# DLRM tower: 16 of 32 units per chunk turned instead of 8, and gathers paced by the products

**Trace summary.** How to read it: one execution, slowest core, us unless ns; L and a number is a source line. 1 busy time by engine, 2 the same in 40 slices (tenths; PEclk the granted TensorE clock), 3 DMA queues, 4 the chain that set the end, 5 groups by cost and what they waited for, 6 DMA issues and landing times.

```text
span 249.3 us, 8768 instructions
## 1 busy us (share of the span) xinstructions
PE 221.1 (89%) x3476; PEld 179.1 (72%) x3476; DVE 156.5 (63%) x188; ACT 139.7 (56%) x1054; POOL 121.1 (49%) x132
## 2 busy tenths in 40 slices
PE   0158896999969997999999999999999999999984
PEld 0046664677748874988789778897898889878883
DVE  0024557297682787375797886549878883688921
ACT  2000629446980079657793297875960998549001
POOL 4777777777777777777777777700000000000000
PEclk9999998699997999999999999999999999999999
DMA  6777879811111111111111111100000000000000
GB/s 183 242 240 206 247 230 314 287 29 32 28 27 29 29 30 26 29 29 27 29 29 30 28 30 30 25 11 3 3 3 3 4 1 4 3 3 3 3 0 0
DMA packets 7593, 15.63 MB, mean 63 GB/s; under 512 B 2817, under 2 KB 3073, under 8 KB 7426
## 3 DMA queue, kind: packets, MB, share of 16 engines
q1 hardware_dynamic: 3458, 10.89, 13.3%
q0 software_dynamic: 4096, 4.20, 8.2%
HBM read 15.08 MB, written 0.00 MB: 60 GB/s over the span
## 4 chain that ended last, share of the span: by engine, by line
PE 81%; issue 5%; DVE 4%; ACT 4%; DMA 3%; POOL 2%; DVEq 0%
PE pu L435 37%; PE pz L452 17%; PE pu L427 12%; PE pt L459 5%; PE pt L404 5%; ACT turned L256 3%; PE pt L471 3%; DVE prod L345 2%; DMA emb<-in_tbl,idx 2%; POOL emb L237 2%; DVE turned L331 2%; PE pu L459 1%; PE pt L481 1%; ACT eT L247 1%; DMA idx<-in_ids 1%
## 5 line engine op out<-in xcount | busy, mean ns | idle before, releaser
L345 DVE TENSOR_TENSOR prod<-pu,eT 128x1024 f32<-128x1024 f32 (+3 forms) x128 | 111.9, 916 | 77.0 <-PE pu L435 76.7
L237 POOL DMA_INDIRECT emb<-in_tbl,idx x128 | 120.9, 945 | 41.1 <-issue 38.7
L256 ACT ACTIVATE turned<-turned 128x64 f32<-128x64 f32 x496 | 118.8, 245 | 15.8 <-DVE turned L331 15.3
L435 PEld LDWEIGHTS pu<-eT,ws 64*128 64x128 f32 x1536 | 97.1, 196 | 20.9 <-issue 17.8
L435 PE MATMUL pu<-eT,ws 64*128 64x128 f32 x1536 | 106.7, 288 | 5.4 <-issue 3.2
L256 ACT ACTIVATION_READ_ACCUMULATOR turned<-turned 128x1 f32 x496 | 94.5, 191 | 0.0
L452 PE MATMUL pz<-prod,select 128*32 128x128 f32 x1536 | 49.0, 282 | 0.0
L452 PEld LDWEIGHTS pz<-prod,select 128*32 128x32 f32 x1536 | 42.3, 113 | 9.0 <-DVE prod L345 5.5
L247 ACT COPY eT<-pt 128x128 f32<-128x128 f32 (+2 forms) x32 | 11.7, 366 | 59.5 <-PE pt L404 59.5
L331 DVE TENSOR_TENSOR turned<-pu,emb 128x1024 f32<-128x1024 f32 x32 | 38.9, 1215 | 4.9 <-PE pu L427 4.5
L427 PE MATMUL pu<-ws,eT 64*128 64x512 f32 x128 | 36.0, 639 | 1.8 <-issue 1.5
(11 more groups left out here) (22 smaller groups left out, 19.7 us busy)
## 6 DMA issues: line engine op xcount, KB each, us to landing
ws<-in_w SPq DMA_DIRECT2D x16, 512.0 KB, 4.1
emb<-in_tbl,idx POOLq DMA_INDIRECT x128, 2.5
w1s<-in_w SPq DMA_DIRECT2D x1, 1024.0 KB
zT<-in_dense SPq DMA_DIRECT2D x1, 768.0 KB, 7.6
w2s<-in_w SPq DMA_DIRECT2D x1, 512.0 KB
idx<-in_ids SPq DMA_DIRECT2D x1, 64.0 KB, 1.8
identity<-in_ident SPq DMA_DIRECT2D x1, 64.0 KB, 1.9
w3s<-in_w SPq DMA_DIRECT2D x1, 1.0 KB
```

What stands on the lines that cost most here:

```text
L237: nc.gpsimd.indirect_dma_start(out=emb[:, c, x, :], out_offset=None, in_=tables[x], in_offset=bass.IndirectOffsetOnAxis(ap=idx[:, c, x:x + ...
L256: i = nc.scalar.activation(t, t, ACT.Copy, accum_out=zB[:, b // NT % 2, b % NT * 16 + v:b % NT * 16 + v + 1])
L345: nc.vector.tensor_tensor(p[:, banks, slots, :], u[:, banks, slots, :], e, ALU.mult).then_inc(mult_done, 1)
L435: i = nc.tensor.matmul(pu[:, t % UR, bank, slot, :], ws[rows, u, slot, :], eT[rows, k, cols(c)], start=True, stop=True)
```

**Old kernel.**

| what | value |
|---|---|
| median of 3 runs | 250.74 us (250.37 to 251.12) |
| profiled execution | 251.44 us; its span 249.3 us |
| TensorE busy | 221.1 us (89%) |
| TensorE weight loads | 179.1 us (72%), beside the matmuls |
| VectorE busy | 156.5 us (63%) |
| ScalarE busy | 139.7 us (56%) |
| GpSimd busy | 121.1 us (49%), all gathers |

**Task.**

```python
e = stack([tbl_f[ids[:, f]] for f in range(32)], axis=1)      # 512 x 32 x 64
p, q = e[:, ids_x, :], e[:, ids_y, :]                         # 496 pairs (i < j)
z = einsum('bpj,bpj->bp', einsum('bpi,pij->bpj', p, w), q)    # 512 x 496
h = concatenate([z, dense_ctx], axis=1)                       # 512 x 512
h = maximum(h @ W_top1 + b_top1, 0)                           # 512
h = maximum(h @ W_top2 + b_top2, 0)                           # 256
y = h @ W_top3                                                # 1
```

**Modification.** Sixteen units per chunk are turned instead of eight, so the sums over partitions fill two tiles of 128 rows instead of three, and the turned ones fill two instead of one. The row sums of the turned units are shared: 32 units by ScalarE, 21 by VectorE (one reduction each, at listed steps), and 11 units of the last chunk by GpSimd (six halving additions each). ScalarE takes its row sums four steps after the products instead of one. From the second chunk on GpSimd waits, before each gather, for one more unit's products of the chunk before. The transposes of chunks 0, 2 and 3 are put further ahead of their use, those of chunk 1 are done in groups of four pairs, the places of the three layers move, layer 1 is done in two halves, and the sums of four units follow three steps after the last of them instead of two.

```diff
-TURNED = [3, 6, 9, 12, 16, 20, 23, 26]
+TURNED = [2, 3, 4, 6, 9, 10, 11, 12, 15, 16, 19, 20, 21, 23, 24, 28]
 SUMMED = [u for u in range(NU) if u not in TURNED]
-ZA = 3
+ZA = 2
-BY_VECTOR = [(), (), (), (7,)]
+BY_VECTOR = [{0: 3, 4: 10, 5: 10, 7: 14, 10: 19, 12: 25, 13: 29}, {2: 6, 4: 9, 6: 12, 7: 17, 10: 19, 12: 22}, {1: 6, 4: 9, 5: 11, 8: 16, 10: 20, 12: 23, 14: 27}, {0: 4}]
+BY_POOL = (2, 3, 4, 6, 7, 8, 9, 10, 11, 12, 15)
+ROWS_LATE = 4
-GROUPS = [(0, k, 1) for k in range(KP)] + [(1, k, 2) for k in range(0, KP, 2)]
-GROUPS += [(c, k, 4) for c in range(2, BCH) for k in range(0, KP, 4)]
+XN = [1, 4, 4, 4]
+GROUPS = [(0, k, 1) for k in range(KP)] + [(c, k, XN[c]) for c in range(1, BCH) for k in range(0, KP, XN[c])]
-AHEAD = [1, 3, 4, 4]
-MLP_AT = {"z": 8, "l1": 12, "l2": 16, "l3": 19}
+AHEAD = [4, 3, 9, 9]
+MLP_AT = {'z': 4, 'l1a': 7, 'l1b': 12, 'l2': 17, 'l3': 24}
-SUMS = {min(NS, step_a(SB * i + SB - 1) + 2): i for i in range(BCH * NA // SB)}
+SUMS_LATE = 3
+SUMS = {min(NS, step_a(SB * i + SB - 1) + SUMS_LATE): i for i in range(BCH * NA // SB)}
...
             for c in range(BCH):
                 for x in range(FIELDS):
+                    if c:
+                        pool.wait_ge(u_ready, (c - 1) * NU + x + 1)
                     nc.gpsimd.indirect_dma_start(
...
+            for b in range(last * NT, BCH * NT):
+                if row_summer(b) == "pool":
+                    pool.wait_ge(mult_done, mults(step_b(b)))
+                    pool.wait_ge(zt_ready, last - 1)
+                    halves = rows_done(b - 1, "pool") * 5
+                    t = turned[:, b % RB, :, :]
+                    for i in range(5):
+                        n = EMB >> i + 1
+                        if i:
+                            pool.wait_ge(halved, halves + i)
+                        nc.gpsimd.tensor_tensor(t[:, :, 0:n], t[:, :, 0:n], t[:, :, n:2 * n], ALU.add).then_inc(halved, 1)
+                    pool.wait_ge(halved, halves + 5)
+                    z = zB[:, last % 2, b % NT * 16:b % NT * 16 + 16]
+                    nc.gpsimd.tensor_tensor(z, t[:, :, 0], t[:, :, 1], ALU.add).then_inc(rows_pool, 1)
...
-            for t in range(-1, NS):
-                for user in TURNS[t]:
+            for t in range(-1, NS + ROWS_LATE):
+                for user in TURNS.get(t, ()):
                     through_pt(*user)
                 for b in range(BCH * NT):
-                    if step_b(b) == t - 1 and not by_dve(b):
+                    if step_b(b) == t - ROWS_LATE and row_summer(b) == "act":
                         row_sums(b)
...
                 multiply(t)
                 for b in range(BCH * NT):
-                    if step_b(b) == t - 1 and by_dve(b):
+                    if row_summer(b) == "dve" and t == b // NT * NU + BY_VECTOR[b // NT][b % NT]:
                         row_sums(b)
```

More of the change, by code:

```diff
@@ L45 @@
 ZCH = 4
-ZA = 3
+ZA = 2
 ZU = NA // ZA
 Z_ORDER = [z for z in range(ZCH) if z != ZA - 1] + [ZA - 1]
-assert NU == 32 and NT == 8 and all(UNITS[u][0] == "four" for u in TURNED)
+assert NU == 32 and NT == 16 and all(UNITS[u][0] == "four" for u in TURNED)
 assert ZCH * P == FIELDS * (FIELDS - 1) // 2 + DENSE
-BY_VECTOR = [(), (), (), (7,)]
+BY_VECTOR = [{0: 3, 4: 10, 5: 10, 7: 14, 10: 19, 12: 25, 13: 29}, {2: 6, 4: 9, 6: 12, 7: 17, 10: 19, 12: 22}, {1: 6, 4: 9, 5: 11, 8: 16, 10: 20, 12: 23, 14: 27}, {0: 4}]
+BY_POOL = (2, 3, 4, 6, 7, 8, 9, 10, 11, 12, 15)
 def step_a(a):
@@ L62, in step_b, with row_summer, rows_done @@
     return b // NT * NU + TURNED[b % NT]
[L65 to L71, removed]
+def row_summer(b):
+    if b // NT == BCH - 1 and b % NT in BY_POOL:
+        return "pool"
+    return "dve" if b % NT in BY_VECTOR[b // NT] else "act"
+def rows_done(b, engine):
+    return sum(row_summer(v) == engine for v in range(b + 1))
 def slot_of(u, bank, slot):
@@ L111, in first @@
     return c * NU + next(u for u in range(NU) if any(k in slot_of(u, b, s)[:2] for b in range(2) for s in range(4)))
-GROUPS = [(0, k, 1) for k in range(KP)] + [(1, k, 2) for k in range(0, KP, 2)]
-GROUPS += [(c, k, 4) for c in range(2, BCH) for k in range(0, KP, 4)]
+XN = [1, 4, 4, 4]
+GROUPS = [(0, k, 1) for k in range(KP)] + [(c, k, XN[c]) for c in range(1, BCH) for k in range(0, KP, XN[c])]
 NG = len(GROUPS)
-AHEAD = [1, 3, 4, 4]
-MLP_AT = {"z": 8, "l1": 12, "l2": 16, "l3": 19}
+AHEAD = [4, 3, 9, 9]
+MLP_AT = {'z': 4, 'l1a': 7, 'l1b': 12, 'l2': 17, 'l3': 24}
 USERS = [(max(-1, first(c, k) - AHEAD[c]), "x", g) for g, (c, k, _) in enumerate(GROUPS)]
-USERS += [((c + 1) * NU + at, what, c) for c in range(BCH) for what, at in MLP_AT.items()]
+USERS += [((c + 1) * NU + at, what, c) for c in range(BCH) for what, at in MLP_AT.items()
+          if c < BCH - 1 or what != "l1b"]
 USERS.sort(key=lambda v: (min(v[0], NS), v[1] != "x", v[0], v[2]))
@@ L179, in dlrm_tower @@
         rows_dve = sem("rows_by_vector")
+        halved = sem("halved_by_gpsimd")
+        rows_pool = sem("rows_by_gpsimd")
         u_ready = sem("u_ready")
@@ L261, in copy_z, with layer1 @@
                 nc.scalar.copy(zT[:, ZA:ZCH, cols(c)], pt[:, 0:ZCH - ZA, :]).then_inc(pt_read, 1)
-            def layer1(c):
-                act.wait_ge(h1_ready, c + 1)
+            def layer1(c, half):
+                act.wait_ge(h1_ready, 2 * c + half + 1)
                 act.wait_ge(s_mlp, 16 * 5)
@@ L268, in layer1 @@
                     act.wait_ge(h2_ready, c)
-                for n in range(N1):
-                    if not by_vector(c, n, N1):
-                        i = nc.scalar.activation(h1[:, n, :], l1_out(c, n), ACT.Relu, bias=b1s[:, n:n + 1])
+                for n in range(2 * half, 2 * half + 2):
+                    i = nc.scalar.activation(h1[:, n, :], l1_out(c, n), ACT.Relu, bias=b1s[:, n:n + 1])
                 i.then_inc(pt_read, 1)
@@ L291, in through_pt @@
                     copy_z(v)
-                elif what == "l1":
-                    layer1(v)
+                elif what == "l1a":
+                    layer1(v, 0)
+                elif what == "l1b":
+                    layer1(v, 1)
                 elif what == "l2":
@@ L297, in through_pt @@
                     layer3(v)
-            for t in range(-1, NS):
-                for user in TURNS[t]:
+            for t in range(-1, NS + ROWS_LATE):
+                for user in TURNS.get(t, ()):
                     through_pt(*user)
                 for b in range(BCH * NT):
-                    if step_b(b) == t - 1 and not by_dve(b):
+                    if step_b(b) == t - ROWS_LATE and row_summer(b) == "act":
                         row_sums(b)
             copy_z(last)
-            layer1(last)
+            layer1(last, 0)
             layer2(last)
@@ L324, in multiply @@
                     if b >= RB:
-                        dve.wait_ge(rows_act, rows_done(b - RB, False))
-                        dve.wait_ge(rows_dve, rows_done(b - RB, True))
+                        dve.wait_ge(rows_act, rows_done(b - RB, "act"))
+                        dve.wait_ge(rows_dve, rows_done(b - RB, "dve"))
+                        if rows_done(b - RB, "pool"):
+                            dve.wait_ge(rows_pool, rows_done(b - RB, "pool"))
                     for f in range(m, m + 4):
@@ L382, in _ @@
             z_rows(last, ZA - 1, ZA)
-            dve.wait_ge(h1_ready, BCH)
+            dve.wait_ge(h1_ready, 2 * BCH)
             for n in range(N1 // 2, N1):
@@ L409, in transpose_z @@
                 pt_free("z", c)
-                pe.wait_ge(rows_act, rows_done(c * NT + NT - 1, False))
-                pe.wait_ge(rows_dve, rows_done(c * NT + NT - 1, True))
+                pe.wait_ge(rows_act, rows_done(c * NT + NT - 1, "act"))
+                pe.wait_ge(rows_dve, rows_done(c * NT + NT - 1, "dve"))
+                if c == last:
+                    pe.wait_ge(rows_pool, rows_done(c * NT + NT - 1, "pool"))
                 for i in range(ZCH - ZA):
@@ L454, in sums, with layer1 @@
                 mm.then_inc(sum_done, 1)
-            def layer1(c, zs):
-                for n in range(N1):
+            def layer1(c, ns, zs):
+                for n in ns:
                     for z in zs:
                         i = nc.tensor.matmul(l1_out(c, n), w1s[:, z, n * P:(n + 1) * P], zT[:, z, cols(c)],
-                                             start=(z == 0), stop=(z == ZA - 1))
-                if z == ZA - 1:
-                    i.then_inc(h1_ready, 1)
+                                             start=(z == Z_ORDER[0]), stop=(z == Z_ORDER[-1]))
+                    if z == Z_ORDER[-1] and n % 2:
+                        i.then_inc(h1_ready, 1)
             def layer2(c):
@@ L469, in layer2 @@
                         else:
-                            pe.wait_ge(pt_read, PLACE["l1", c] + 1)
+                            pe.wait_ge(pt_read, PLACE["l1a" if i < 2 else "l1b", c] + 1)
                         mm = nc.tensor.matmul(l2_out(c, n), w2s[:, i, n * P:(n + 1) * P], h1[:, i, :],
@@ L488, in through_pt @@
```

(15 more changed lines are left out.)

**Estimate beforehand.** The prediction took TensorE to bound the kernel once the first chunk is through. It summed 250.7 minus 2, 2, 3 and 3, plus 1.5 for chunk 0, to near 242 us, range 235 to 248.

**After the run.** The edit saved 8.1% of the run time.

| | before | after |
|---|---|---|
| median of 10 runs | 251.36 us (250.37 to 253.02) | 231.36 us (230.25 to 231.99) |
| ratio | | 0.9189, 95% interval 0.9161 to 0.9217 |
| span of the profiled execution | 249.3 us | 230.5 us |

The kernel is 20 us faster; 242 us were forecast, with 235 to 248 as the range, so the gain was more than twice what was expected. The page of the kernel after: busy time by engine, then the 40 slices of 5.8 us.

What follows compares the result with a forecast made beforehand.

Steps and rivals of the forecast that it cites:

- the step that failed: Chunk 0: first product about 6 us later, fewer sums and waits give back 4 to 5 us, loss 1 to 2 us.
- the late start: Chunk 0: transposes four steps ahead put the first product behind twelve gathers instead of six, about 6 us later.
- 16.3 us of row sums from TensorE: Whole kernel: 32 units leave TensorE's summed kind at 0.51 us each, 16.3 us in all, 4.1 us per chunk.
- VectorE would be level with TensorE: Chunks 1 and 2: VectorE at 49 to 50 us, TensorE about 50; imperfect overlap makes 51.5 us each.
- the forecast limit by VectorE: Chunks 0 to 2: 21 reductions add nearly all of 24 us, bringing VectorE to 49 to 50 us per chunk.
- 4 us a unit: Chunk 3: GpSimd's eleven units must fit into 50 us, which allows 4 us each, over three times a VectorE pass.
- the way to slower that was feared: Chunk 3: GpSimd takes 6 us a unit, last transpose comes 20 us late, 258 us; slower had chance 0.11.
- 10 were forecast: Chunks 1 to 3: gains of 2, 2 and 3 us, plus 3 us of chunk 1's copy waits removed.

**Why the prediction was wrong.**

The time fell by 20 us, for two causes of about 12 and 8 us. The larger one was missed. With the new order of the work but only eight units turned the kernel took 239.2 us beside 250.8 us for the kernel before: 11.5 us, by the order alone. Turning sixteen units instead of eight gave the other 8 us, down to 231.4 us. And it gives them only in the new order: with sixteen turned units and the old order the kernel took 270.1 us, 19 us more than before.

**Chunk 0 was the step that failed.** The prediction said that its start would slip by some 6 us, that fewer sums and waits would return 4 to 5 us, and that 1 to 2 us would be lost. The start did slip, from 15.1 to 20.7 us. (Six more gathers, 1.24 us apart, would make 7.4 us, not 6; 5.5 were measured.) But from the first product to step 32 (the first product of chunk 1) chunk 0 took 50.7 us instead of 65.7. The prediction charged the earlier transposes with the late start. Of the 4 to 5 us that it gave back, 4.1 were fewer sums, so the waits of chunk 0 stood in it with next to nothing, and it followed none of them back to its cause. In the kernel before, the 16 row sums of a turned unit, 3.93 us, came one step after the product, and three times ahead of a short copy (0.25 to 0.35 us) that TensorE's next work needed. TensorE stood 1.70, 1.00 and 2.06 us for them. With the shorter waits, nearly all of them from a transpose to its copy, that made 8.7 us of idle TensorE in chunk 0. The page "Perfetto Trace Analysis" of the Trainium skill, section "Tensor Engine Instruction (MATMUL, LD_WEIGHTS)", says of ScalarE that it is a strict FIFO. The traces agree: with the transposes of chunk 0 put back to one step ahead, a transpose done at 36.0 us was copied only at 41.15, behind two units' row sums.

**More was lost in slow matmuls than in waits.** With eight turned units in the new order, the same matmuls of chunk 0 kept TensorE busy for 48.4 us instead of 57.0. The granted clock of that stretch was 1.00 instead of 0.92. So of the 16.5 us that the order took from this stretch, 7.9 were idle time and 8.6 slow matmuls; 5.7 us of the later start stand against them. The slow matmuls have two parts. The first 89 kept TensorE busy for 14.1 us in the kernel before and 10.4 in the new order: in both, sixteen took 2.08 us at first and 1.16 or less from about 30 us on, so the kernel that began 5.7 us earlier did more of them slowly, and at step 7 it was no longer ahead. The other 4.8 us lie between 31.3 us and step 32, where the three waits are. Between 38.4 and 52.0 us of the kernel before, with its waits of 1.70 and 1.00 us, the granted clock was 0.75, part of the time at 1.2 GHz instead of 2.4. The page "TensorE: Matmul & The Clock Gate" of the Trainium skill, section "What's actually happening", says that the throttled state is the default and activity releases it. The traces agree: the first matmuls of each kernel take about twice as long (2.08 us for sixteen against 1.16 or less), and so do some of those behind the waits (2.08 us for four of a turned unit against 1.13 or less).

**Neither half of the order does it alone.** With ScalarE's row sums put back from four steps after the product to one, the kernel took 240.3 us, some 3 us of the loss in chunk 0 and 5 us in chunks 1 to 3. With the transposes of chunk 0 put back from four steps ahead to one, it took 237.4 us, although its first product came 5.1 us earlier. Just these two edits in the kernel before took it to 242.6 us beside 251.1, 8.5 of the 11.5 us. The other 3 us belong to the rest of the new order, and all of them lie in chunk 0's stretch. In that kernel one 3.09 us wait for a copy of chunk 1 was left where transposes still went in twos. That points to the groups of four, which were not tried alone, so the cause of these 3 us is not shown.

**Chunks 1 to 3: the mechanism was right, the size too small.** The prediction took 16.3 us of row sums from TensorE, and the rows show 49.0 against 31.3 us. It took 53.6 us per chunk as the start, which only chunk 1 has; chunks 1, 2 and 3 took 53.9, 51.3 and 50.4 us. As the end it took 51.5, 51.5 and 50 to 51 us, where 48.1, 47.9 and 46.0 were measured. It gave part of the gain away because VectorE would be level with TensorE and the two would not overlap well. VectorE's share was overrated. Its instructions overlap by a little, so that their mean lengths add up to more than its busy time. In chunks 1 and 2 it was busy for 38.4 us each before instead of the 41 used, and for 45 after instead of 49 to 50. TensorE was then busy for 141.77 of 142.00 us. From step 32 to the last product the kernel gained 13.4 us, and 12.4 us of it are missing when eight units are turned. In chunk 0, by contrast, more turned units gained nothing. TensorE was idle for 5.4 of 50.7 us there, against 0.8 us with eight turned. Of these, 2.5 us were waits for VectorE, which was busy for 44.4 us: there the forecast limit by VectorE did act. Another 2.15 us were a wait for a gather at 24.9 us, which took 0.6 us in the trace of the kernel without the gathers' new waits, though those waits do not touch the gathers of chunk 0.

**The tail lost 4 us that the prediction did not have.** The prediction allowed GpSimd 4 us a unit, and it took 3.6, so the way to slower that was feared, at 6 us a unit, did not come about. But it could not use the whole of chunk 3: VectorE's product of the first unit that GpSimd sums is done only at 176.0 us, 8.6 us after the chunk's first step. Eleven units make 39.6 us, one behind the other, and the last ended at 216.0 us, after the last product (213.4). Timelines of GpSimd (start, length, instruction) and of TensorE at the end:

```profile
176.04 3.32 POOL L265 TENSOR_TENSOR turned<-turned 128x512 f32<-128x512 f32 x5 [7.62 <-DVE turned L362]
...
215.78 0.21 POOL L268 TENSOR_TENSOR zB<-turned 128x16 f32<-128x16 f32 x1
```

```profile
211.37 2.06 PE L468 MATMUL pu<-eT,ws 64*128 64x128 f32 x32
216.13 0.41 PE L446 MATMUL pt<-identity,zB 128*128 128x128 f32 x2 [2.71 <-POOL zB L268]
...
218.46 3.14 PE L492 MATMUL pu<-zT,w1s 128*128 128x128 f32 x18
```

TensorE waits 2.71 us for it, and behind the wait the 18 matmuls of layer 1 take 3.14 us, where they took 2.17 before. The tail is 17.1 us instead of 13.1. The wait alone would give less: in the trace of the kernel with chunk 0's transposes one step ahead the same 2.71 us were followed by 18 matmuls in 2.17 us, and the tail was 15.5 us.

**The gathers' new waits did nothing that can be measured.** The prediction had no term for them; without them the kernel took 230.7 us beside 231.4.

Summed up in the spans: chunk 0 gave 9.4 us where a loss of 1.5 was forecast. The chunks behind gave 13.4 us, less 4.0 in the tail, 9.4 us in all, where 10 were forecast. That these agree is luck: chunks 1 to 3 gave 3.4 us more than forecast, and the tail took 4 us that were not in the sum. Chunk 0 is left as the miss, 10.9 us of it.

**What to carry to other kernels.**

A short copy that another engine waits for should never stand in an in-order queue behind long work that nobody needs soon: delay the long work by some steps and ask for the copy some steps earlier, and do both, since leaving out either gave up 6 to 9 us here. Before more work is moved to another engine, look at what is queued there already: the same move cost 19 us in one order and gained 8 in the other. And when a change touches a start-up stage, follow each idle gap of the bottleneck in that stage back to what released it, and look at how fast its first work ran, rather than charge the change with the later start alone: here a start 5.5 us later had cost nothing by step 7.

**What the runs showed of the hardware that was not expected.**

Waits of one to three microseconds were often, but not always, followed by slow matmuls on TensorE. In the kernel before the two stretches around its waits in chunk 0 (1.70 and 1.00 us, then 2.06 us) ran at a granted clock of 0.75 (38.4 to 52.0 us) and 0.86 (69.0 to 80.8 us). In the kernel before with the two edits a wait of 3.09 us stood ahead of 6.3 us at 0.73. But a wait of 1.40 us at 95.4 us of the kernel before left the lengths as they were, and the same 2.71 us wait at the end was followed by slow matmuls in the kernel after and by none with chunk 0's transposes one step ahead. So a trace has to be read for what came behind each wait. In the first microseconds of each kernel, though, the column of the granted clock reads 1.00 while sixteen matmuls take 2.08 us, so there the lengths have to be read, not the column.

GpSimd's additions of one unit took 1273, 737, 458, 322 and 242 ns for 512 down to 32 elements per partition, and 217 ns for the last 16: near 2 ns an element and 180 ns each besides. The page "GPSIMD Engine Reference" of the Trainium skill, section "3.1 Elementwise — side-by-side cycle accounting", gives 4497 ns for an addition of 2048 elements. That works out at an estimated 2.2 ns an element, and the trace agrees in size. Halving with six additions, 3.6 us a unit, is thus about three times as long as VectorE's one reduction (1209 ns), yet it was hidden except for the last unit. VectorE's products stayed at 1214 ns on average, as before.
